# Local attention: the two copies that make a block's shifted tokens are issued by ScalarE instead of VectorE

### What is the reference?

```python
def shift_token(t):
    t1, t2 = jnp.split(t, 2, axis=-1)
    t2 = jnp.pad(t2, ((0, 0), (1, 0), (0, 0)))[:, :-1]
    return jnp.concatenate([t1, t2], axis=-1)
...
h = shift_token(x)
qkv = h @ wqkv
q, k, v = jnp.split(qkv, 3, axis=-1)
...
q = l2norm(q) * qs
k = l2norm(k) * ksc
q, k = rotary_xpos(q, k)
o = local_attention(q, k, v)          # windows of 64 tokens, each sees itself and the one before
x = x + o @ wo
h = shift_token(x)
...                                   # layer norm, gated GELU network, x = x + ...
```

### What was edited?

The two copies of a block are activations (Copy) on ScalarE instead of multiplications by 1.0 on VectorE. Within the step they come after ScalarE's `keep_qk` and before its `exps`; on VectorE they came after `shift_max` and before `normalise`. The semaphore, the two increments, the wait for the old values' projection, and the step are the same. ScalarE now waits for the end of the layer before, and VectorE's addition to `xw` at an even half waits until the copies that still read the old tokens are made.

```diff
--- before.py
+++ after.py
@@ -1014,8 +1014,20 @@
                     act.activation(oT[:, 2 * (g % 2):2 * (g % 2) + 2, u * P:(u + 1) * P],
                                    ps[:, 3, 0:2 * P].rearrange("p (i t) -> p i t", i=2), ACT.Copy).then_inc(ot_cp, 1)
 
+                def shift_tokens(blk):
+                    b, u = blk // NB % B, blk % NB
+                    lo = WIN + u * P
+                    if blk >= NB:
+                        act.wait_ge(v_mm, min(2 * (blk - NB) + 3, (blk // NB) * NU))
+                    act.activation(hT[0:HD, lo:lo + P], xw[0:HD, b * T + u * P:b * T + (u + 1) * P], ACT.Copy).then_inc(h_v, 1)
+                    skip = 1 if u == 0 else 0
+                    act.activation(hT[HD:P, lo + skip:lo + P], xw[HD:P, b * T + u * P + skip - 1:b * T + (u + 1) * P - 1],
+                                   ACT.Copy).then_inc(h_v, 1)
+
                 def attend(l):
                     n0 = l * NW
+                    act.wait_ge(ff_dve, START + l * NFV)
+                    shift_tokens(n0 // 2)
                     for w in range(-PROJ, NW):
                         if w % 2 == 1 and 0 <= w + MUL < NW:
                             inverse_norm((n0 + w + MUL) // 2)
@@ -1025,6 +1037,8 @@
                             keep_turned(n0 + w + WEIGH)
                         if 0 <= w + TURN_QK < NW:
                             keep_qk(n0 + w + TURN_QK)
+                        if w % 2 == 0 and w + PROJ + 1 < NW:
+                            shift_tokens((n0 + w + PROJ + 1) // 2)
                         if 0 <= w + SCORE < NW:
                             exps(n0 + w + SCORE)
                         if 0 <= w + TURN_QK < NW:
@@ -1075,16 +1089,6 @@
                 dve.memset(mask[:, 0].rearrange("p (i r) s -> p i r s", i=2)[:, :, 0, 0:WIN], MASKED).then_inc(made_v, 1)
                 dve.wait_ge(made, NMADE)
                 dve.wait_ge(xw_s, 1)
-
-                def shift_tokens(blk):
-                    b, u = blk // NB % B, blk % NB
-                    lo = WIN + u * P
-                    if blk >= NB:
-                        dve.wait_ge(v_mm, min(2 * (blk - NB) + 3, (blk // NB) * NU))
-                    dve.tensor_scalar(hT[0:HD, lo:lo + P], xw[0:HD, b * T + u * P:b * T + (u + 1) * P], 1.0, None, ALU.mult).then_inc(h_v, 1)
-                    skip = 1 if u == 0 else 0
-                    dve.tensor_scalar(hT[HD:P, lo + skip:lo + P], xw[HD:P, b * T + u * P + skip - 1:b * T + (u + 1) * P - 1],
-                                      1.0, None, ALU.mult).then_inc(h_v, 1)
 
                 def rotate(s):
                     blk, j = s // 2, s % 2
@@ -1132,13 +1136,14 @@
 
                 def add_attention(half):
                     dve.wait_ge(wo_mm, half + 1)
+                    if half % 2 == 0:
+                        dve.wait_ge(h_v, 2 * (NB // 2) * (half + 1) + 2)
                     at = half % (2 * B) * HALF
                     dve.tensor_tensor(xw[:, at:at + HALF], ps[:, 3], xw[:, at:at + HALF], ALU.add).then_inc(res_v, 1)
 
                 def attend(l):
                     n0 = l * NW
                     dve.wait_ge(ff_dve, START + l * NFV)
-                    shift_tokens(n0 // 2)
                     for w in range(-PROJ, NW):
                         if w % 2 == 1 and 0 <= w + MUL < NW:
                             clip((n0 + w + MUL) // 2)
@@ -1147,8 +1152,6 @@
                             sum_squares(n0 + w + PROJ)
                         if 0 <= w + SCORE < NW:
                             shift_max(n0 + w + SCORE)
-                        if w % 2 == 0 and w + PROJ + 1 < NW:
-                            shift_tokens((n0 + w + PROJ + 1) // 2)
                         if 0 <= w + WEIGH < NW:
                             normalise(n0 + w + WEIGH)
                         if w >= 0 and w % (NU // 2) == NU // 2 - 1:
```

### What does the profiler show before the change?

How to read it: one execution, slowest core, us unless ns; L and a number is a source line. 1 busy time by engine, 2 the same in 40 slices (tenths; PEclk the granted TensorE clock), 3 DMA queues, 4 the chain that set the end, 5 groups by cost and what they waited for, 6 DMA issues and landing times. The chain is left out here.

```text
span 3141.7 us, 36589 instructions
## 1 busy us (share of the span) xinstructions
PE 2609.6 (83%) x12232; PEld 1141.1 (36%) x12232; DVE 2283.9 (73%) x3182; ACT 1769.7 (56%) x3094; POOL 792.0 (25%) x520
## 2 busy tenths in 40 slices
PE   7667866759999888999886789999999999897886
PEld 2222222226565435665532122432342243233332
DVE  6999699957776446667534899789879988981345
ACT  5334633436665525666544287688668767865453
POOL 3678167843333004333202001001000100000121
PEclk7888878879999989999998699999999999999998
DMA  2222122210000000000001001000000100001000
GB/s 90 87 89 92 44 94 87 101 35 1 1 1 1 29 7 1 1 1 1 1 0 33 38 20 37 16 32 29 29 15 21 43 16 32 8 2 34 14 13 14
DMA packets 28833, 95.16 MB, mean 30 GB/s; under 512 B 5588, under 2 KB 6720, under 8 KB 26048
## 3 DMA queue, kind: packets, MB, share of 16 engines
q1 hardware_dynamic: 28080, 90.81, 8.2%
q10 hardware_dynamic: 576, 2.10, 0.2%
HBM read 81.49 MB, written 11.40 MB: 30 GB/s over the span
## 5 line engine op out<-in xcount | busy, mean ns | idle before, releaser
L1600 ACT ACTIVATE d_PT<-d_ps 128x512 f32<-128x512 f32 x1024 | 569.5, 595 | 187.4 <-PE d_ps L1538 182.0
L1813 DVE TENSOR_REDUCE d_mx<-d_ps 128x1 f32<-128x1024 f32 x512 | 608.9, 1218 | 55.5 <-PE d_ps L1488 51.1
L1538 PE MATMUL d_ps<-d_QS,d_KS 128*128 128x512 bf16 x1024 | 371.5, 387 | 57.6 <-ACT d_PT L1600 42.8
L222 PE MATMUL m_ps<-m_hC,m_ident 128*128 128x512 f32 x512 | 310.4, 744 | 102.2 <-POOL m_hC L216 92.7
L1488 PE MATMUL d_ps<-d_KS,d_QS 96*128 96x512 bf16 x1024 | 328.9, 405 | 43.0 <-ACT d_qf L1637 17.3
L414 ACT ACTIVATE m_ps<-m_dt,m_neg_a 128x512 f32<-128x512 f32 x256 | 176.5, 691 | 321.8 <-DVE m_hs L568 213.6
L1549 PE MATMUL d_ps<-d_PT,d_Vd 128*9 128x512 f32 x2048 | 271.3, 602 | 0.7 <-ACT d_PT L1600 0.7
L781 POOL TENSOR_TENSOR l_t<-l_t 128x512 f32<-128x512 f32 x128 | 162.4, 1269 | 411.9 <-DVE l_t L1102 411.9
L216 POOL TENSOR_TENSOR m_hC<-m_hs,m_Cs 128x1024 f32<-128x1024 f32 x86 | 211.2, 2460 | 196.0 <-DVE m_hs L568 182.0
L1538 PEld LDWEIGHTS d_ps<-d_QS,d_KS 128*128 128x128 bf16 x1024 | 93.9, 97 | 390.1 <-ACT d_PT L1600 330.5
L814 PE MATMUL l_ps<-l_wqk,l_hT 128*128 128x512 f32 x256 | 148.6, 664 | 93.0 <-DVE l_hT L1086 84.6
(11 more groups left out here) (316 smaller groups left out, 4755.5 us busy)
## 6 DMA issues: line engine op xcount, KB each, us to landing
m_Cs<-m_scratch_c SPq DMA_DIRECT2D x64, 512.0 KB, 3.8
m_xpad<-m_scratch_b SPq DMA_DIRECT2D x32, 512.0 KB, 4.7
d_KS<-d_scratch_qk SPq DMA_DIRECT2D x16, 576.0 KB
d_QS<-d_scratch_qk SPq DMA_DIRECT2D x48, 192.0 KB
d_scratch_qk<-d_shared SPq DMA_DIRECT2D x24, 256.0 KB, 3.2
xT<-in_xT SPq DMA_DIRECT2D x4, 512.0 KB, 3.6
l_tab<-in_l_tables SPq DMA_DIRECT2D x2, 1024.0 KB, 4.8
summed<-d_shared ACTq DMA_DIRECT2D x4, 512.0 KB, 2.6
```

The source lines that it names most:

```text
L222: mm = pe.matmul(out[:, c * HALF:(c + 1) * HALF], lhsT, rhs(c), start=start, stop=stop)
L1538: pe.matmul(ps[:, e % 2], KS[:, h, kb * P:(kb + 1) * P], QS[:, h, c * HALF:(c + 1) * HALF], start=True, stop=True).then_inc(st_mm, 1)
L1600: act.activation(PT[:, n % 2, e // 2, e % 2 * HALF:(e % 2 + 1) * HALF], ps[:, e % 2], ACT.Exp).then_inc(exp_a, 1)
L1813: dve.tensor_reduce(mx[:, k:k + 1], slot(*job), AX_X, ALU.max).then_inc(empties(*job), 1)
```

### How fast was the old version?

| | before |
|---|---|
| median of 3 runs | 3142.97 us (3141.88 to 3143.89) |
| profiled execution, time | 3143.46 us |
| profiled execution, span | 3141.7 us |
| PE busy | 2609.6 us (83%) |
| DVE (VectorE) busy | 2283.9 us (73%) |
| ACT (ScalarE) busy | 1769.7 us (56%) |
| POOL (GpSimd) busy | 792.0 us (25%) |
| DVE copies L1084 / L1086, 64 of each | 207 / 224 ns shortest, from 668.0 to 1519.4 us |
| PE and PE's weight loads idle until the copy L1086 | 84.6 and 91.8 us |

### Faster or slower?

| | before | after |
|---|---|---|
| median | 3142.68 us (3141.88 to 3143.89, 4 runs) | 3119.34 us (3116.43 to 3121.24, 4 runs) |
| profiled execution, span | 3141.7 us | 3119.4 us |
| PE busy | 2609.6 us (83%) | 2594.7 us (83%) |
| DVE busy | 2283.9 us (73%) | 2256.4 us (72%) |
| ACT busy | 1769.7 us (56%) | 1801.2 us (58%) |

What follows compares the result with a forecast made beforehand. The prediction took a loop through ScalarE and VectorE, not TensorE's projection, to bound the steady part. Gains of 4, 11 and 2 us less 3 us for the clock sum to 14 us: 3129 us, range 3117 to 3140.

Steps and rivals of the forecast that it cites:

- the heads: Start of each layer: the first copies need not wait for the tables, 2 us gained.
- the ramps: Steps before each layer's first scores: copies hidden behind ScalarE's square save 1.58 us about 3.5 times a layer, 11 us.
- the half ends: Output projection of each half sequence: an earlier projection before it gives about 0.25 us, 16 times, 4 us.
- The steady part gains nothing: Steady steps of local attention, most of 850 us: the copies are off the closing loop, so almost no gain.
- The clock: Ramps: TensorE's slow clock (2.04 us for a projection) may end later in the work, 3 us lost.
- Slower by copies that delay the square: ScalarE's copies delay square or exponentials by 0.2 us in each of 64 blocks: 3156 us; chance of slower 0.04.

### Why was the prediction right on where the time lay and 10 us short?

**The main cause.** The kernel got 23.3 us faster because the copies of a block used to stand late in VectorE's list for a step, behind the sum of squares, the max and the subtraction, and where the projection itself holds up the work that place delayed it: ahead of a layer's first projection (the heads), before the first scores (the ramps) and in the steps with an output projection (the half ends). It is the place and not the engine: with both copies left on VectorE but moved ahead of the rotation, into its idle time, the kernel took 3124.3 us instead of 3142.9, and both layers shortened from the first sum of squares to the last subtraction by 8.0 us each, where ScalarE's copies gave 7.7 and 8.8 us. What the engine adds is the head of a layer, where VectorE still scales the rotary tables.

**The steady part gains nothing: right.** The prediction said that the loop runs through ScalarE's exponentials, copies and square and VectorE's rotation, sum, max and subtraction, and not through the projection, though TensorE is the busiest engine and idled 0.91 us for the copies of most blocks. Ahead of every block but the first of each layer that wait is gone, and the steps are 5.68 and 5.29 us as before. Work put on the loop shows it from the other side: with the copies between max and subtraction they arrived earlier than before, TensorE waited 0.30 us instead of 0.91, and the kernel got slower by 0.66%, 0.49 us for each of 54 blocks. The Trainium skill, page "Perfetto Trace Analysis", section "Optimizing Scalar/DVE Operations", says that shifting work from VectorE to ScalarE may pay if VectorE is saturated; here VectorE was not (it idled 1.53 us of such a step ahead of the rotation), and the run with the copies left on it agrees.

**The ramps: right in mechanism, 11 us predicted, 10.1 measured.** Until the scores start, the loop is project, square, rotate, project. The first projection of a block came 2.41 us after the start of the second half of the rotation and now comes 0.83 us after it, 1.58 us less. The prediction counted this 3.5 times a layer; it came for three blocks, with 1.58, 1.58 and 1.34 us in the first layer and 2.18, 1.58 and 1.66 us in the second, and by the fourth the steady loop has taken over. So 10.1 us is near 11 in part by luck: the 2.18 us hold 0.6 us of clock, as the layer's second projection took 1.45 us instead of 2.04. Nor did the prediction see that 0.7 of the 1.58 us was VectorE's copy waiting for GpSimd (last section).

**The half ends: 4 us predicted, 6.4 measured; the term was mis-sized twice.** The prediction gave each of 16 half ends 0.25 us, an estimate without a working. Twelve gave 0.50 us each, 6.0 us: a step with a half end takes 7.63 us instead of 8.13. The last one inside each layer took 7.52 us before and after, since no copies are left to make there, and the very last is the end of the layer. The remaining 0.4 us are single steps that ran up to 0.15 us longer in the execution before. In a step that ends a half TensorE used to run from the projection, which the copies held back, to the output projection without waiting for another engine, and its weighing (L862) started 0.54 us after ScalarE's copy of the turned weights (L1003) had ended. Now TensorE waits 0.33 us for the exponentials, and its weighing starts 0.05 us after that copy. So the output projection comes forward by 0.5 us. The lines before:

```profile
1298.80 0.59 ACT L1003 ACTIVATE l_pT<-l_ps 128x512 f32<-128x512 f32 x1
...
1299.93 0.69 PE L862 MATMUL l_ps<-l_V,l_pT 128*64 128x65 f32 x16
...
1300.55 3.70 PE L882 MATMUL l_ps<-l_oT,l_wo 128*128 128x512 f32 x8
```

and after:

```profile
1281.29 0.59 ACT L1003 ACTIVATE l_pT<-l_ps 128x512 f32<-128x512 f32 x1
...
1281.93 0.69 PE L862 MATMUL l_ps<-l_V,l_pT 128*64 128x65 f32 x16
...
1282.55 3.70 PE L882 MATMUL l_ps<-l_oT,l_wo 128*128 128x512 f32 x8
```

**The heads: 2 us predicted, 3.1 measured up to the first projection, 3.8 with what follows it.** The prediction said that the first copies of a layer need no longer wait until VectorE has scaled the tables. In the first layer this gives only 0.85 us up to the first projection, as ScalarE's copies start right behind the load of its activation table, which the prediction did not count:

```profile
667.44 1.28 ACT L1074 ACT_TABLE_LOAD   x1 [6.44 <-DVE l_mask L1089]
668.74 0.31 ACT L1022 ACTIVATE l_hT<-l_xw 64x128 f32<-64x128 f32 x1
```

Before, the second layer's copies stood behind four scalings of the tables on VectorE:

```profile
1163.29 2.48 DVE L1160 SCALAR_TENSOR_TENSOR l_tab<-l_tab,l_qks 128x512 f32<-128x512 f32 x4
...
1165.81 0.22 DVE L1084 TENSOR_SCALAR l_hT<-l_xw 64x128 f32<-64x128 f32 x1
1166.06 0.23 DVE L1086 TENSOR_SCALAR l_hT<-l_xw 64x127 f32<-64x127 f32 x1
...
1166.34 2.08 PE L814 MATMUL l_ps<-l_wqk,l_hT 128*128 128x512 f32 x2 [3.76 <-DVE l_hT L1086]
```

Now ScalarE makes them while VectorE scales:

```profile
1154.89 2.49 DVE L1163 SCALAR_TENSOR_TENSOR l_tab<-l_tab,l_qks 128x512 f32<-128x512 f32 x4
...
1155.01 0.31 ACT L1022 ACTIVATE l_hT<-l_xw 64x128 f32<-64x128 f32 x1 [12.45 <-DVE l_xw L1198]
1155.34 0.31 ACT L1024 ACTIVATE l_hT<-l_xw 64x127 f32<-64x127 f32 x1
...
1155.70 1.12 PE L814 MATMUL l_ps<-l_wqk,l_hT 128*128 128x512 f32 x2 [1.52 <-ACT l_hT L1024]
```

The projection of the second layer starts 2.25 us sooner after the layer before, and takes 1.12 us instead of 2.08: it still has the granted clock of 2.4 GHz, where before, behind 3.76 us of idling, it ran at 1.2 GHz. This gives 0.8 us more behind its start.

**The clock: 3 us of loss predicted, 2.2 us of gain at the layer ends measured; this step failed in its sign.** The prediction feared that TensorE's slow stretch around the ramp would reach further into the work. It lasted 34.1 us instead of 37.5 in the first layer and 17.1 us instead of 27.3 in the second, and before and after it ended in the layer's sixth projection, which took 1.41 and then 1.65 us in the first layer, 1.82 and then 1.74 us in the second. So the 3 us of loss did not come. And at the end of each layer the clock fell to 1.2 GHz for 3.4 us instead of 6.8, which made the last output projection shorter. Before and after:

```profile
1064.37 6.12 PE L882 MATMUL l_ps<-l_oT,l_wo 128*128 128x512 f32 x8 [0.56 <-ACT l_oT L1014]
```

```profile
1057.44 5.30 PE L882 MATMUL l_ps<-l_oT,l_wo 128*128 128x512 f32 x8 [0.56 <-ACT l_oT L1014]
```

From the last subtraction to the last addition each layer gained 1.1 us, 0.8 us of it in this output projection. It does not belong to one place of the copies: with only the first five blocks on ScalarE it gave 1.1 us too, with only the later ones 0.1 us, and with the copies ahead of the rotation one layer saw no slow stretch there and gave 2.7 us. Why the clock falls where it does was not settled; the sum of the prediction had no row for it. Of the 9.3 us by which the predicted sum of 14 us fell short, 5.2 lie in this step, 2.4 in the half ends and 1.8 in the heads, and the ramps gave 0.9 less than forecast; the rest, 0.8 us, lies outside these terms. The time fell inside the predicted range although the sum was short in three of four terms.

**Slower by copies that delay the square: did not come.** The prediction's one way to a slower kernel was that ScalarE's copies delay its square or its exponentials. ScalarE made each copy in 0.30 us, both within 0.63 us, and idled another 1.24 us ahead of the exponentials.

### What carries over to other kernels?

An engine that is busiest and waits for a small piece of work need not set the pace: follow the loop through the in-order lists of all engines, from one result back to the same result a step later, and see whether the small piece is on it. Then look at the ramps and at the irregular steps apart, since there another loop closes and the same piece can cost its full delay. Before work is given to another engine, try it at an idle place in the list where it is: here that brought 18.6 of 23.3 us.

### What did the runs show of the hardware?

A VectorE copy of 64x128 f32 from SBUF to SBUF took 0.21 us, but 0.92 us when it was issued in the middle of a GpSimd addition in SBUF: it ended 0.08 us after that addition in the steady part with the copies ahead of the max (1308.85 against 1308.77) and with the copies ahead of the subtraction (1307.86 against 1307.78, then 0.32 us long). VectorE's max and subtraction, which read PSUM, kept their 0.68 and 0.69 us beside the same addition, and so did its sum of squares, which reads SBUF, beside GpSimd's multiplication (0.67 to 0.68 us). So a VectorE instruction does not always wait for GpSimd; the sum of squares never began inside the addition, so that pair was not seen. The copy's wait was in the ramps of the kernel before as well:

```profile
677.08 1.26 POOL L781 TENSOR_TENSOR l_t<-l_t 128x512 f32<-128x512 f32 x1 [2.80 <-DVE l_t L1102]
...
677.51 0.91 DVE L1084 TENSOR_SCALAR l_hT<-l_xw 64x128 f32<-64x128 f32 x1
```

so that 0.7 of the 1.58 us that a ramp block lost was the wait for GpSimd. ScalarE's copies took 0.30 to 0.31 us beside the same additions. The Trainium skill, page "SBUF — State Buffer", section "SBUF: two separate sides", says that VectorE and GpSimd share a pair of ports, which the first to start holds for its whole instruction while the other is blocked, but only where the VectorE instruction runs in a two-port performance mode, or reads two inputs from SBUF beside a GpSimd instruction that reads SBUF, and that ScalarE never waits. The traces agree with the blocking and with ScalarE's part; which mode the copy ran in they do not show. This wait was not in the prediction, and it made the run with the copies ahead of the max 40 us slower than expected.
